# Fused SSD and local-attention layers on eight cores: load holds, fills moved to GpSimd, another order, 22 warm-up products

### What is the reference?

```python
x = x + layernorm(ssd(layernorm(x), W_xproj, dt_bias, A_log, D))
x = x + layernorm(ffn(layernorm(x), ...))

def ssd(x, W_xproj, dt_bias, A_log, D):      # one head of 128, state of 64, one chunk of T = 512
    dt, B, C = split(x @ W_xproj.T)          # 1, 64, 64 columns
    dt = softplus(dt + dt_bias); A = -exp(A_log)
    y = Y_diag + Y_off                       # C B^T * exp(segsum(A dt)) applied to x * dt
    return y + x * D

def ffn(x, ...):                             # two layers
    for l in range(2):
        h = shift_token(x)
        q, k, v = split(h @ wqkv[l])         # 8 heads of 64
        q, k = l2norm(q) * q_scale, l2norm(k) * k_scale
        q, k = rotary_xpos(q, k)
        x = x + local_attention(q, k, v, window=64) @ wo[l]
        h = layernorm(shift_token(x)) * ln_g[l] + ln_b[l]
        a, g = split(h @ w1[l] + b1[l])      # hidden 341
        x = x + (a * gelu(g)) @ w2[l] + b2[l]
    return x
```

### Which lines change?

1. The sync queue waits for the first four short rows (`s_rows`) before it loads the second sequence and the mask constants, and for the last two (`s_more_rows`) before the rotary tables and all that follows.
2. Five kinds of fills (`minus_half`, `par_rows`, the first columns of `kT`, the ends of `hM`, the end of `w1_s`) are done by GpSimd, at the start of its queue, and signal `s_setup`. Those left on VectorE signal the new `s_fill`, and the TensorE steps that need them wait for it.
3. `ORDER` and `BANKS` are other lists, over the same steps and tiles.
4. `WARM_UPS` holds one entry: 22 products ahead of `wx_turn`, into the bank of the first tile of the list.

```diff
@@ -126,42 +126,42 @@
          + [s for z, layer in PAIRS for s in qkv_steps(z, layer)])
 
 ORDER = [
-    10, 13, 11, 5, 0, 14, 12, 2, 15, 22, 3, 1, 48, 23, 16, 6, 4, 24, 49, 25, 19, 28, 50, 26, 51, 29, 27, 54, 33, 30, 55, 53, 31,
...
+    10, 13, 11, 12, 14, 0, 15, 22, 1, 48, 23, 2, 49, 25, 3, 24, 16, 4, 26, 50, 27, 19, 51, 17, 28, 33, 54, 18, 20, 53, 29, 74,
+    52, 55, 30, 8, 59, 21, 75, 56, 9, 77, 31, 57, 76, 32, 5, 100, 80, 78, 34, 81, 58, 6, 82, 60, 101, 83, 35, 84, 102, 36,
...
@@ -186,19 +186,19 @@
 TILES = [tile for i in ORDER if STEPS[i][0] in READERS for tile in tiles_of(STEPS[i])]
 
 BANKS = [
-    0, 1, 2, 3, 2, 0, 3, 2, 0, 3, 2, 3, 1, 4, 1, 0, 4, 2, 4, 0, 1, 2, 0, 4, 3, 4, 3, 1, 3, 3, 0, 4, 1, 2, 4, 3, 5, 6, 3, 5, 2,
...
+    0, 1, 2, 3, 1, 2, 3, 0, 1, 3, 2, 0, 3, 2, 4, 5, 2, 4, 5, 1, 0, 5, 1, 0, 3, 0, 1, 0, 1, 1, 1, 3, 5, 4, 1, 2, 6, 1, 6, 2, 3,
...
 
 
 WARM_UPS = {
-    ("wx_turn", 0, 0, 0): 8, ("ssd_seg", 1, 0, 1): 4, ("turn_k", 0, 0, 0): 2}
+    ("wx_turn", 0, 0, 0): (22, 0)}
 
 
 def build(nc, x, w_xproj, dt_bias, a_log, d_skip, wqkv, q_scale, k_scale, wo, ln_g, ln_b, w1, b1, w2, b2, const, out):
@@ -427,6 +427,7 @@
         s_masks = semaphore("s_masks")
         s_setup = semaphore("s_setup")
         s_ones = semaphore("s_ones")
+        s_fill = semaphore("s_fill")
         s_spread = semaphore("s_spread")
         s_more_rows = semaphore("s_more_rows")
         s_rows_mm = semaphore("s_rows_mm")
@@ -472,6 +473,9 @@
                 self.links += 1
                 return self.links
 
+        N_PAR = 16 * (2 + CHUNKS)
+        N_IDENT, N_ROWS, N_MORE_ROWS, N_ROPES, N_WOUT, N_WMLP = 16 * 2, 16 * 4, 16 * 2, 16, 16 * DEPTH, 16 * 4 * DEPTH
+
         block = ctx.enter_context(nc.Block())
 
 
@@ -485,8 +489,10 @@
 
             load(0, 0)
             sp.dma_start(cst[:, 0:3 * P], const[:, 0:3 * P]).then_inc(s_ident, 16)
+            sp.wait_ge(s_rows, N_ROWS)
+            load(1, 1)
             sp.dma_start(cst[:, 3 * P:7 * P], const[:, 3 * P:7 * P]).then_inc(s_mask_rows, 16)
-            load(1, 1)
+            sp.wait_ge(s_more_rows, N_MORE_ROWS)
             sp.dma_start(ropes[:, :, :, :, :],
                          const[:, 7 * P:].rearrange("p (c m a f) -> p c m a f", c=2, m=BLK, a=2)).then_inc(s_ropes, 16)
             sp.dma_start(wqkv_s[:, 0, :], wqkv[0]).then_inc(s_wqkv[0], 16)
@@ -532,10 +538,6 @@
                                      outb[z][:, HB * h:HB * (h + 1), :]).then_inc(s_store, 16)
             section(Count())
             sp.wait_ge(s_store, 16 * 2 * SEQS)
-
-        N_PAR = 16 * (2 + CHUNKS)
-        N_IDENT, N_ROWS, N_MORE_ROWS, N_ROPES, N_WOUT, N_WMLP = 16 * 2, 16 * 4, 16 * 2, 16, 16 * DEPTH, 16 * 4 * DEPTH
-
 
         @block.tensor
         def _(pe):
@@ -611,9 +613,11 @@
 
                 for name, z, layer, arg, n in count.steps():
                     if name in READERS:
+                        if (name, z, layer, arg) in WARM_UPS:
+                            products, at = WARM_UPS[(name, z, layer, arg)]
+                            warm_up(products, free(*TILES[at]))
                         sides = [free(*tile) for tile in tiles_of((name, z, layer, arg))]
                         to = sides[0]
-                        warm_up(WARM_UPS.get((name, z, layer, arg), 0), to)
                     if name == "turn_x":
 
 
@@ -657,7 +661,7 @@
                         h = arg
                         cols = HT + h
                         pe.wait_ge(s_wmlp, N_WMLP)
-                        pe.wait_ge(s_setup, 1)
+                        pe.wait_ge(s_fill, 1)
                         pe.wait_ge(s_pads, 1)
                         pe.wait_ge(s_gate, count.after("gate", z, layer, (h, CHUNKS - 1)))
                         for j, size in enumerate(KS):
@@ -1282,14 +1287,10 @@
                                         ALU.add).then_inc(s_wo_add, 1)
             v.memset(zeros_h[:, :, :], 0.0).then_inc(s_zeros, 1)
             v.memset(ones[:, :], 1.0).then_inc(s_ones, 1)
-            v.memset(par_rows[:, :], 0.0)
-            v.memset(w1_s[:, :, :, HID:], 0.0)
             for z in range(2):
-                v.memset(kT[z][:, :, 0:WIN], 0.0)
                 v.memset(v_even[z][WIN:P, 0, :, :], 0.0)
-                v.memset(hM[z][:, 0:T + 1:T], 0.0)
-                v.memset(uT[z][D // 2:96, CHUNKS - 1, 1:T + 1], 1.0)
-            v.memset(minus_half[:, :], -0.5).then_inc(s_setup, 1)
+                last = v.memset(uT[z][D // 2:96, CHUNKS - 1, 1:T + 1], 1.0)
+            last.then_inc(s_fill, 1)
             section(Count())
 
 
@@ -1364,6 +1365,12 @@
                         x = rot[:, slot, a, :].rearrange("p (h f) -> p h f", h=HEADS)
                         scale = rnorm[:, ((n + 1) // 2) % 2, a * HEADS:(a + 1) * HEADS].unsqueeze(2).to_broadcast([P, HEADS, DH])
                         g.tensor_tensor(x, x, scale, ALU.mult).then_inc(s_qk_scale, 1)
+            g.memset(minus_half[:, :], -0.5)
+            g.memset(par_rows[:, :], 0.0)
+            for z in range(2):
+                g.memset(kT[z][:, :, 0:WIN], 0.0)
+                g.memset(hM[z][:, 0:T + 1:T], 0.0)
+            g.memset(w1_s[:, :, :, HID:], 0.0).then_inc(s_setup, 1)
             for z in range(2):
                 g.memset(oT[z][:, :, 0:T + 2:T + 1], 0.0)
                 last = g.memset(uT[z][:, :, 0:T + 2:T + 1], 0.0)
```

### Where does the old version spend its time?

One profiled execution on the slowest core, in us unless ns is written; L12 is line 12 of the kernel. 1 busy time (PEld: TensorE's weight loads), 2 busy tenths in 40 slices (PEclk: granted clock), 3 DMA queues, 4 the chain that ended last, 5 costly groups with the idle time before them and its releaser, 6 DMA issues.

```text
span 221.1 us, 6129 instructions; the slowest of 8 cores (220.2 to 221.1 us)
## 1 busy us (share of the span) xinstructions
PE 201.0 (91%) x2097; PEld 144.7 (65%) x2097; DVE 161.6 (73%) x444; ACT 157.1 (71%) x505; POOL 129.4 (59%) x142
## 2 busy tenths in 40 slices
PE   5399997969669999999999999999999999999990
PEld 1268773445454657785788875658775789889880
DVE  7645699999999998833986538999588364546754
ACT  2055453539667889999899999897999999562310
POOL 0282233597878599982789514599959944401211
PEclk9655899999999999999999999999999999999997
DMA  5997000220200220210310000200002410000001
GB/s 125 266 254 212 0 3 1 47 47 18 58 1 3 50 49 3 47 27 0 76 28 0 3 3 0 49 0 3 4 3 47 117 34 0 3 0 3 25 28 47
DMA packets 7651, 9.33 MB, mean 42 GB/s; under 512 B 777, under 2 KB 5316, under 8 KB 7620
## 3 DMA queue, kind: packets, MB, share of 16 engines
q1 hardware_dynamic: 7464, 8.86, 15.5%
q10 hardware_dynamic: 156, 0.07, 0.1%
HBM read 4.73 MB, written 0.52 MB: 24 GB/s over the span
## 4 chain that ended last, share of the span: by engine, by line
PE 61%; DVE 22%; issue 6%; ACT 4%; DMA 3%; ACTq 1%; POOL 1%; POOLq 0%; DVEq 0%
PE shared L546 10%; PE shared L651 9%; PE shared L858 6%; PE shared L844 6%; PE shared L830 5%; PE shared L714 4%; PE shared L823 4%; DVE rs L1203 3%; DVE ss L1211 3%; DMA short_rows<-in_L_ffn_k_scale_dram 3%; PE shared L666 3%; ACT probs L1021 2%; DVE rot L1202 2%; DVE nmx L1268 2%; DVE xnew L1162 2%
## 5 line engine op out<-in xcount | busy, mean ns | idle before, releaser
L546 PE MATMUL shared<-wqkv_s,hM 128*128 128x512 f32 x96 | 46.4, 604 | 1.4 <-DVE hM L1086 1.3
L1021 ACT ACTIVATE probs<-shared,nmx 128x128 f32<-128x128 f32 x128 | 45.7, 396 | 2.7 <-DVE nmx L1268 2.5
L1348 POOL TENSOR_TENSOR probs<-probs,rl 128x512 f32<-128x512 f32 x32 | 33.1, 1039 | 22.5 <-DVE rl L1275 22.5
L1342 POOL TENSOR_TENSOR rot<-rot,rs 128x512 f32<-128x512 f32 x32 | 40.4, 1273 | 8.4 <-DVE rs L1203 8.2
L1366 POOL TENSOR_TENSOR rot<-rot,rnorm 128x512 f32<-128x512 f32 x32 | 32.9, 1042 | 6.5 <-ACT rnorm L945 6.2
L1021 ACT ACTIVATION_READ_ACCUMULATOR probs<-shared,nmx 128x1 f32 x128 | 30.2, 236 | 0.0
L546 PEld LDWEIGHTS shared<-wqkv_s,hM 128*128 128x128 f32 x96 | 16.0, 189 | 14.9 <-issue 6.4
L1268 DVE TENSOR_REDUCE nmx<-shared 128x4 f32<-128x512 f32 x32 | 20.9, 681 | 4.3 <-PE shared L823 4.0
L651 PE MATMUL shared<-hnT,w_s 128*128 128x256 f32 x96 | 23.5, 389 | 0.1
L1202 DVE TENSOR_TENSOR rot<-shared,tab_c 128x512 f32<-128x512 f32 x32 | 21.7, 679 | 1.7 <-ACT sq L937 1.4
L1203 DVE TENSOR_TENSOR rs<-shared,tab_s 128x512 f32<-128x512 f32 x32 | 21.7, 677 | 0.0
(11 more groups left out here) (137 smaller groups left out, 394.3 us busy)
## 6 DMA issues: line engine op xcount, KB each, us to landing
v_even<-v_odd SPq DMA_DIRECT2D x28, 128.0 KB, 2.3
wqkv_s<-in_L_ffn_wqkv_dram SPq DMA_DIRECT2D x2, 768.0 KB, 8.6
w_s<-in_L_ffn_w_dram SPq DMA_DIRECT2D x2, 341.0 KB
xin<-in_L_attn_x_dram SPq DMA_DIRECT2D x2, 256.0 KB, 4.7
ropes<-const_dram SPq DMA_DIRECT2D x1, 512.0 KB, 9.0
wo_s<-in_L_ffn_wo_dram SPq DMA_DIRECT2D x2, 256.0 KB, 6.7
out_dram<-xnew SPq DMA_DIRECT2D x4, 128.0 KB, 1.9
cst<-const_dram SPq DMA_DIRECT2D x1, 256.0 KB, 5.9
```

What stands on the lines that cost most here:

```text
L546: return mm(to, hM[z][:, m * P:(m + 1) * P], wqkv_s[:, layer, a * INNER:(a + 1) * INNER], start=True, stop=True)
L1021: last = activation(probs[:, (n - 1) % RING, h, :], bank("scores", z, layer, arg)[:, h * P:(h + 1) * P], ACT.Exp, bias=nmx[:, (n - 1) % RI ...
L1342: g.tensor_tensor(rot[:, slot, a, :], rot[:, slot, a, :], rs[:, slot, a, :], ALU.add).then_inc(s_rope_add, 1)
L1348: g.tensor_tensor(pair, pair, rl[:, (n - 1) % RING, :].unsqueeze(2).to_broadcast([P, 4, P]), ALU.mult).then_inc(s_p_norm, 1)
```

### How fast was the old version?

| what | us |
|---|---|
| median of 3 runs | 223.57 (223.13 to 224.28) |
| the profiled execution, its time | 223.1 |
| its span, slowest core (range of the eight) | 221.1 (220.2 to 221.1) |
| TensorE busy | 201.0 (91%) |
| VectorE busy | 161.6 (73%) |
| ScalarE busy | 157.1 (71%) |
| GpSimd busy | 129.4 (59%) |

### What happened to the run time?

The edit cost 4.6% of the run time.

The changed kernel takes 234.0 us (median of 4 runs, 233.15 to 235.81), the kernel before 223.93 us (4 runs, 223.13 to 224.57): a ratio of 1.046 (95% interval 1.039 to 1.054), 10 us slower. The profiled execution took 233.15 us with a span of 231.4 us on its slowest core (228.7 to 231.4 us over the eight). In some executions, whatever the kernel, cores of a die run at a lower clock and some 20 us longer; the times leave these out, and with them the few executions that took over 1.5% more than the fastest of their kernel, and where an experiment had few others, the spans of its undisturbed cores are given instead.

A forecast was written before the change was run, and what follows sets the result against it. The prediction took TensorE at its lower clock to bound the stretch up to 24 us: 223.57 - 3.7 (0.7 earlier start, 3 clock) + 0.5 (VectorE busy after 40 us), near 220.4 us, range 216.8 to 224.4.

The forecast's parts named there:

- the new order was given 0, with 2 us either way: All later stages: the new order moves them, its rows can't be read, so 0 with 2 us either way.
- the later large loads lie off the path: Loads held behind the short rows: said, like the fills given to GpSimd, to lie off the path; no time counted.
- The 22 products were to end at 7.5 to 8 us: Start of TensorE: 22 products on zeros last until 9.8 us at 0.40 us each, 7.5 to 8 if the clock rises.
- The work was to start near 8 us: First real work on TensorE: begins at about 8 us, 0.7 us sooner, directly behind busy time.
- To win some 3 us at the front by the clock: TensorE from 9 to 24 us: 14 us of work takes 7 to 8 at the upper clock; 3 us counted as won.
- The strongest way to the other side: Clock stays low through the 22 products, work starts 1.1 us later, order loses another microsecond after 40 us: 225.7 us; slower 0.16.

### Why was the prediction wrong?

**The cause.** The kernel became 10 us slower, and the new order of the steps is the cause: put alone into the kernel before it made it 11.2 us slower (235.0 against 223.8 us, ratio 1.050, 1.047 to 1.054). Taken out of the changed kernel, with the rest left in, it gave back 5.8 of the 10 us (228.2 against 234.0). The forecast was 220.4 us, a gain of 3.2 us.

**The step that failed: the new order was given 0, with 2 us either way.** It was said that what the order does can't be read from the rows. What it does first can be read from the list and the rows together. Every engine walks one list in order. The new list has the second sequence's state product ahead of the first sequence's projections, and VectorE's part of it too. With just the rest of the new list behind the old front, TensorE stood 2.70 us ahead of that product, with the tokens to project turned and at hand, and the first projection began at 38.8 instead of 36.2 us. With the whole new order it began at 40.4 us: TensorE stood 0.86 us ahead of that product, 2.06 us for the first sequence's tokens and 1.29 us for their copy. Then the new list has 12 projection tiles ahead of the first attention scores, the old one 6; at 0.86 us a tile (two matmuls of 0.43 us at the upper clock) six tiles are 5.2 us in which VectorE and ScalarE get no scores to work on. The first scores came 9.2 us late (56.8 against 47.6 us), the first MLP product 13.8 us late, and the end 11.4 us late on the core. Cut in two at the first projection, the new front alone cost about 6 us and the new rest alone 9 us: they overlap, and both have that state product ahead of the first projection. A late front is not needed for the loss, though: with the new order and the parameter rows in time, five of eight cores began the first projection at 32.6 to 33.4 us, 3 us before the old kernel, and still had the first scores at 47.9 to 49.0 us and the first MLP product 4 to 6 us late. With the old order kept up to the first MLP the kernel took 226.6 us in its one timed execution, so some 3 us are left for the late layers.

**Waits and clock are both in the order's 11 us, and their shares stay open.** In the gap ahead of the late projections TensorE was busy 0.76 of 3 us, the granted clock fell to 0.50, and eight projection matmuls took 0.84 us each, the next six 0.43. With the order alone the same 2097 matmuls took 208.6 instead of 201.0 us, and TensorE's idle time grew by 3.3 us. With 61 products on zeros in the gaps the clock stayed at 1.00 from 36 to 95 us, and the cores still took 229.8 to 232.7 us, where without them they took 228.6 to 233.2 us; but 8.4 us of those products stand in the chain of waits themselves and can hide as much.

**A second step failed: "the later large loads lie off the path".** The large loads do, but five loads of 1 to 2 KB stand behind them in the same queue. The parameter rows were there only at 16.4 us; TensorE had reached their turn at 12.4 us and stopped for 4.09 us, and the clock that the products on zeros had just won was gone until 28 us. With these five loads issued ahead of the hold the kernel took 228.5 instead of 234.0 us (ratio to the kernel before 1.021 in place of 1.046). With the stop left in and filled with products, the first projection began at 36.3 instead of 40.0 us: most of what the stop costs up to there is the clock; at the end about half is, by the medians of the cores' spans. The Trainium skill, in "TensorE: Matmul & The Clock Gate", section "HAM oscillation — how this bites in real kernels", describes this as matmul bursts between waits for DMA in which the clock drops; the trace agrees, with 1.00 before the stop and 0.50 from 15 us on.

**What was right, and what was luck.** The 22 products were to end at 7.5 to 8 us with the clock rising on the way, and they ended at 7.73 us with the clock up. The work was to start near 8 us, 0.7 us sooner than at 8.71; on the slowest core it started at 7.57. That gain is luck: 8.71 us was the latest of eight cores, and the median start went from 7.3 to 8.0 us. To win some 3 us at the front by the clock was the right mechanism, where the clock lasted: on the new order, with the parameter rows in time, five cores reached the first projection 3 us before the old kernel, and holds, fills and products together were worth 6.5 us (228.5 against 235.0).

**It was right only on that order, though.** With the old order the rest of the change was 1.6% slower than the kernel before (226.3 to 228.9 us), not faster: TensorE waited 2.3 us for the first normalized tokens at the slowest core, and its clock then stayed at 0.50 up to 39 us. The six products that the change drops ahead of two later steps may add to that: left out, the clock fell between 33 and 42 us on four of eight cores, and put back, on none in the one execution with a trace. Whether they are worth any time isn't shown: put back, the kernel took 224.7, 229.2 and 229.5 us. The prediction gave their removal no term. Here again the slowest of eight cores counts: in one execution the cores took from 219.9 to 227.1 us, by when each one's clock rose or fell.

**The strongest way to the other side** named a clock that stays low through the 22 products and one more microsecond for the order, 225.7 us. The clock did rise within the 22 products, was lost behind them, and the order cost 11 us. The range of 216.8 to 224.4 us rested on 2 us for a list of 874 steps, of which no row had been read.

### What carries over to other kernels?

Where in-order engines walk one list, a new list can be the largest part of a change, not its noise: look in it for the first use of each chain that the other engines live on (here the first projection and the first scores), count what now stands ahead of it, and price that with the rows of the old profile. A warm clock is only worth what the next wait leaves of it, so before holding back large loads, follow every small one that shares their queue to its first reader. Products that keep the clock up stand in the way themselves when they run on past the moment at which the awaited data are there: 61 of them in the gaps of this order held the clock at 1.00 and gave no time back, with 8.4 us of them in the chain of waits. And a start time read on one core is no start time of the kernel: the slowest core's first work came at 8.71 us, the median core's at 7.3.

### What did the runs show of the hardware?

The granted clock of the records can be off at the start of a run. In the kernel before, one core's records say 1.00 from 9 to 15 us while its matmuls take the time of the lower level: four products of L750 took 1.09 us, as on the core whose records say 0.50. First the stretches, then the chain, both of that core:

```profile
9.00:12.00 3.00, 2.86 (x11) 2.19 (x11) 1.65 (x12) 1.54 (x6) 1.29 (x2) 1.00 0.99 326
12.00:15.00 3.00, 3.00 (x12) 2.26 (x10) 2.53 (x4) 2.05 (x7) 3.00 (x4) 1.00 0.99 270
```

```profile
10.47 1.09 PE shared L750 x4
```

So durations of a known matmul decide, and the mean clock of a core (0.995 and 0.958 side by side before, at spans within 1 us) is no measure of what the clock cost it. The Trainium skill, in "TensorE: Matmul & The Clock Gate", section "Seeing it yourself", calls the recorded clock events of this chip unreliable; this trace agrees, by the 1.09 us beside the 1.00.
